# Similarity stage with one norm and pairs in halves, attentions in halves of heads, in an eight-core four-layer transformer kernel

**Profile.** How to read it: one execution, slowest core, us unless ns; L and a number is a source line. 1 busy time by engine, 2 the same in 40 slices (tenths; PEclk the granted TensorE clock), 3 DMA queues, 4 the chain that set the end, 5 groups by cost and what they waited for, 6 DMA issues and landing times.

```text
span 339.1 us, 4866 instructions; the slowest of 8 cores (326.5 to 339.1 us)
## 1 busy us (share of the span) xinstructions
PE 302.1 (89%) x1836; PEld 203.8 (60%) x1844; DVE 160.2 (47%) x383; ACT 117.4 (35%) x278; POOL 40.7 (12%) x57
## 2 busy tenths in 40 slices
PE   5988579999999699799999999897999988998973
PEld 2565368797676325564566576585677776676621
DVE  2487602388772556232141322413886124735475
ACT  2037212124772451322534233242322234840321
POOL 1344991000000200000000000001000000002010
PEclk9999959999999589858999999999799998999998
DMA  7999985149400989706887825740399600000000
GB/s 133 307 325 175 259 280 177 49 111 259 133 2 1 296 193 346 287 13 222 262 256 240 267 97 172 282 163 2 106 275 291 213 0 0 3 0 2 0 3 15
DMA packets 20144, 52.68 MB, mean 155 GB/s; under 512 B 3414, under 2 KB 5816, under 8 KB 19512
## 3 DMA queue, kind: packets, MB, share of 16 engines
q1 hardware_dynamic: 19816, 52.00, 50.9%
q10 hardware_dynamic: 304, 0.36, 0.6%
HBM read 52.22 MB, written 0.13 MB: 154 GB/s over the span
## 4 chain that ended last, share of the span: by engine, by line
PE 71%; DVE 8%; SPq 7%; DMA 5%; ACT 3%; issue 3%; POOL 1%; DVEq 0%; ACTq 0%
PE PS L449 28%; PE PS L1399 8%; SPq L90 6%; DMA ring_fold<-in_x1down 5%; PE PS L857 3%; PE PS L1051 2%; PE PS L1057 2%; PE PS L981 2%; PE PS L944 2%; PE PS L1037 2%; PE PS L1392 2%; PE PS L813 2%; PE PS L1261 2%; PE PS L346 1%; PE PS L1865 1%
## 5 line engine op out<-in xcount | busy, mean ns | idle before, releaser
L449 PE MATMUL PS<-ring_stream,xnT 128*128 128x352 f32 (+1 forms) x136 | 56.0, 558 | 0.0
L449 PEld LDWEIGHTS PS<-ring_stream,xnT 128*128 128x128 f32 x136 | 27.1, 203 | 20.3 <-issue 14.5
L152 POOL TENSOR_TENSOR ln_rstd<-ln_var_eps,consts 128x1 f32<-128x1 f32 x13 | 7.2, 552 | 223.7 <-DVE ln_var_eps L133 190.6
L1399 PE MATMUL PS<-ring_stream,at_PT 128*128 128x256 f32 (+1 forms) x118 | 28.0, 379 | 0.0
L1517 DVE SCALAR_TENSOR_TENSOR f_h<-PS,f_p,f_sg 128x176 f32<-128x176 f32 (+1 forms) x24 | 11.7, 515 | 34.2 <-PE PS L449 34.1
L1865 PE MATMUL PS<-zeros 128*128 128x512 bf16 x69 | 20.3, 403 | 3.1 <-DVE zeros L2080 1.2
L1399 PEld LDWEIGHTS PS<-ring_stream,at_PT 128*128 128x128 f32 (+1 forms) x118 | 21.3, 190 | 2.3
L1436 ACT ACTIVATE f_sg<-PS 128x352 f32<-128x352 f32 (+1 forms) x17 | 8.9, 526 | 34.1 <-PE PS L449 30.3
L128 DVE BATCH_NORM_STATS2 ln_stats<-PS 128x6 f32<-128x256 f32 x10 | 4.3, 432 | 30.3 <-PE PS L1057 12.6
L1172 DVE TENSOR_REDUCE la_nmx<-PS 128x2 f32<-128x514 f32 x16 | 11.1, 691 | 11.5 <-PE PS L981 11.5
L1443 ACT ACTIVATE at_PT<-PS 128x256 f32<-128x256 f32 (+1 forms) x17 | 8.2, 484 | 21.8 <-PE PS L1392 21.8
(11 more groups left out here) (315 smaller groups left out, 564.9 us busy)
## 6 DMA issues: line engine op xcount, KB each, us to landing
ring_stream<-in_f1stream SPq DMA_DIRECT2D x24, 512.0 KB, 5.0
ring_stream<-in_f2stream SPq DMA_DIRECT2D x18, 352.0 KB, 4.4
ring_stream<-in_x1wide SPq DMA_DIRECT2D x8, 448.0 KB, 3.8
ring_stream<-in_f2stream SPq DMA_DIRECT2D x9, 384.0 KB, 4.0
ring_fold<-in_x1down SPq DMA_DIRECT2D x4, 640.0 KB, 14.2
ring_fold<-in_x3down SPq DMA_DIRECT2D x8, 320.0 KB, 6.3
ring_wide<-in_x3wide SPq DMA_DIRECT2D x8, 320.0 KB, 7.3
ring_fold<-in_x3narrow SPq DMA_DIRECT2D x8, 288.0 KB, 7.6
```

The source lines that it names most:

```text
L449: mm = pe.matmul(out, lhsT, rhs, start=(n == 0), stop=(n == len(pairs) - 1))
L1399: mm = pe.matmul(self.total, self.hT[0:cw, n % 2, i, :], w[0:cw, i * D:(i + 1) * D], start=False, stop=(n == self.N - 1 and i == len(self. ...
```

**Starting point.**

| what | value |
|---|---|
| span of the slowest core (core 4), spans of all cores | 339.1 us, 326.5 to 339.1 us |
| mean granted TensorE clock of core 4 | 0.941 |
| TensorE busy, VectorE, ScalarE, GpSimd | 302.1, 160.2, 117.4, 40.7 us |
| HBM read | 52.22 MB |
| x1 ends (first statistics of s1) | 107.42 us |
| s1 and a1 (to the first statistics of f1) | 107.42 to 144.92 us |
| granted clock in 107.4 to 129.8, 129.8 to 144.9 | 0.77, 0.91 |
| DMA share and rate in 129.8 to 144.9 | 0.83, 304 GB/s |
| f1, first statistics to those of x2 | 144.92 to 202.16 us |
| x2 | 202.16 to 217.53 us |
| x3, first statistics to those of a3 | 275.71 to 306.42 us |
| a3 | 306.42 to 321.94 us |

**Computes.**

```python
def _L1_attn_ref(x, gamma, beta, W1, b1, W2, b2, W3, b3, Wqkv, bqkv, Wout, bout):   # 32 heads of 2
    mu, var = jnp.mean(x, -1, keepdims=True), jnp.var(x, -1, keepdims=True)
    xn = (x - mu) * jax.lax.rsqrt(var + LN_EPS) * gamma + beta
    h = jnp.einsum('bsd,fd->bsf', xn, W1)
    pair = jax.nn.relu(h[:, :, None, :] - h[:, None, :, :] + b1)
    pair = jax.nn.relu(jnp.einsum('bijf,gf->bijg', pair, W2) + b2)
    sim = jnp.einsum('bijg,og->bijo', pair, W3)[..., 0] + b3[0]
    sim = sim.at[:, diag, diag].set(0.0)
    _, top_idx = jax.lax.top_k(sim, 3)                       # mask: 0 at the top 3, -inf elsewhere
    q, k, v = jnp.split(jnp.einsum('bsd,ed->bse', xn, Wqkv) + bqkv, 3, axis=-1)
    attn = jax.nn.softmax(heads(q) @ heads(k).T / math.sqrt(2) + mask)
    return x + (attn @ heads(v)) @ Wout.T + bout

x = x + _L1_xattn_ref(_layernorm(x), ctx_512, ...)           # latent attention, 257 keys
x = x + _L1_attn_ref(_layernorm(x), ...)                     # a norm, and a norm again inside
x = x + _L1_ffn_ref(_layernorm(x), ...)                      # 8 experts of 512
x = x + _L2_xattn_ref(_layernorm(x), ctx_512, ...)           # 16 heads of 16
x = x + _L2_attn_ref(_layernorm(x), ...)
x = x + _L2_ffn_ref(_layernorm(x), ...)                      # 16 experts and a shared one
x = x + _L3_xattn_ref(_layernorm(x), ctx_512, ...)
x = x + _L3_attn_ref(_layernorm(x), ...)                     # 16 heads of 16
x = x + _L3_ffn_ref(_layernorm(x), ...)
```

**Patch.** The similarity stage computes mean and variance once: the inverse root of the second norm comes from the first variance ((1+e)v + e*e), and the residual takes its own. ScalarE and VectorE each move one half of the transposed tokens. The pairs are stored as [j, i] in halves of 16, in three buffers rather than two (two of them in memory of a later stage), the fourth batch gets its ReLU on VectorE, and queries and values are computed within the stage. ScalarE copies the keys out of PSUM; VectorE spreads the first sequence's keys and GpSimd the other three. The attentions a1, x2 and a3 run their softmax, transposes, weighing and output transposes in two halves of heads, and their output sum is opened (old sum, residual, biases) ahead of the first transposes. The fold unit of a1.scores is gone, each later point takes the unit before it, and x3.start takes two. The DMA bookings move accordingly.

```diff
-        self.idle = {2: (4, 1, 2), 3: (3, 1, 2)}.get(r, (0, 0, 0))
+        self.idle = {1: (1, 1, 2), 2: (3, 1, 1), 3: (3, 1, 1)}.get(r, (0, 0, 0))
+        self.NP = 1 if r == 0 else 2
+        self.first, self.chain = (0, 0) if r == 0 else (2 * r - 1, 5 * r - 2)
...
-        self.psS = g.PS[:, 1:3, :].rearrange("p k n -> p (k n)")[:, 0:self.SW]
-        self.psT = g.PS[:, 3:5, :].rearrange("p k n -> p (k n)")[:, 0:self.SW]
+        self.PW = self.SW // self.NP
+        self.psS = [g.PS[:, 1 + h, 0:self.PW] for h in range(self.NP)]
+        self.psT = [g.PS[:, 3 + h, 0:self.PW] for h in range(self.NP)]
...
+        self.resid, self.total = resid, g.PS[:, 1, 0:D] if r == 0 else g.PS[:, 0, D:2 * D]
...
+    def scores_tensor(self, pe):
+        g, s = self.g, self.s
+        pe.wait_ge(s["q_kept"], self.r + 1)
+        W = self.HPC * S
         if self.late:
-            mm.then_inc(self.s["scored"], 1)
+            for h, ps in enumerate(self.psS):
+                for b in range(BT):
+                    if h == 0:
+                        pe.wait_ge(*((s["k_spread"], self.k_spreads + 1) if b == 0 else (g.s1.s["spread"], 1 + b)))
+                    pe.matmul(ps[b * S:(b + 1) * S, :], self.qT[:, 0, b * S:(b + 1) * S],
+                              self.Kbd[:, 0, b, h * self.PW:(h + 1) * self.PW], start=True, stop=False)
+            return
+        for m in range(self.FC):
+            pe.wait_ge(s["k_spread"], self.k_spreads + 1 + (m if self.by_part else 0))
+            ps = self.psS[0][:, m * W:(m + 1) * W] if self.NP == 1 else self.psS[m]
+            for b in range(BT):
+                mm = pe.matmul(ps[b * S:(b + 1) * S, :], self.qT[:, m, b * S:(b + 1) * S], self.Kbd[:, m, b, :],
+                               start=False, stop=self.NP == 2 or m == self.FC - 1)
+            if self.NP == 2:
+                mm.then_inc(s["scored"], 1)
+        if self.NP == 1:
+            mm.then_inc(s["scored"], 1)
+    def add_tensor(self, pe):
+        g, w, bias, R = self.g, self.w, self.bias, self.R
+        g.carry(pe, self.total, self.kept, self.resid)
+        if "v" in bias:
+            pe.matmul(self.total, bias["v"][0:R, 0:1].to_broadcast([R, P]), w["o"][0:R, 0, :], start=False, stop=False)
+        if "o" in bias:
+            pe.matmul(self.total, g.ones[0:1, 0:P], bias["o"][0:1, :], start=False, stop=False)
+    def turn_tensor(self, pe, h):
+        pe.wait_ge(self.s["exped"], self.first + h + 1)
+        for c in range(self.PW // P):
+            at = h * self.PW + c * P
+            mm = pe.transpose(self.psT[h][:, c * P:(c + 1) * P], self.sc[:, at:at + P], self.g.ident)
+        mm.then_inc(self.s["turned"], 1)
+    def weigh_tensor(self, pe, h):
+        pe.wait_ge(self.s["p_kept"], self.first + h + 1)
+        V, n = 4 * self.HD, self.PW // P
+        for b in range(BT):
+            for c in range(n):
+                k = h * n + c
+                mm = pe.matmul(self.g.PS[b * S:(b + 1) * S, 2 if h else 5, c * V:(c + 1) * V], self.PT[:, k, b * S:(b + 1) * S],
+                               self.Vbd[:, b, k * V:(k + 1) * V], start=True, stop=True)
+        mm.then_inc(self.s["weighed"], 1)
...
+        self.scores_tensor(pe)
         if self.late:
             self.mask_tensor(pe)
-            g.fill_tensor(pe, self.group + ".scores")
-        else:
-            mm.then_inc(s["scored"], 1)
...
+            self.turn_tensor(pe, 0)
+            self.add_tensor(pe)
+        else:
+            self.add_tensor(pe)
+            g.warm(pe, self.idle[0], 4)
+            self.turn_tensor(pe, 0)
+            self.turn_tensor(pe, 1)
+            g.warm(pe, self.idle[1], 2)
         pe.wait_ge(s["v_spread"], 2 * r + 2)
-        V = 4 * self.HD
-        for b in range(BT):
...
+        for h in range(self.NP):
+            self.weigh_tensor(pe, h)
...
-        if "v" in bias:
-            pe.matmul(self.total, bias["v"][0:R, 0:1].to_broadcast([R, P]), w["o"][0:R, 0, :], start=False, stop=False)
...
+            pe.wait_ge(s["normed"], self.first + (m + 1 if FC == 2 else 2))
+            pe.transpose(g.PS[0:R, 1 + 2 * m, 0:P], self.ao[:, m * R:(m + 1) * R], g.ident).then_inc(s["o_turned"], 1)
         for m in range(FC):
+            pe.wait_ge(s["o_kept"], self.o_parts + m + 1)
...
-        g.fill_scalar(a, self.group + ".queries")
-        g.fill_scalar(a, self.group + ".scores")
...
+        if not self.own:
+            g.fill_scalar(a, self.group + ".scores")
+        for h in range(self.NP):
+            a.wait_ge(s["shifted"], self.first + h + 1)
+            part = self.sc[:, h * self.PW:(h + 1) * self.PW]
+            a.activation(part, part, ACT.Exp).then_inc(s["exped"], 1)
+        n = self.PW // P
+        for h in range(self.NP):
+            a.wait_ge(s["turned"], self.first + h + 1)
+            a.activation(self.PT[:, h * n:(h + 1) * n, :].rearrange("p c n -> p (c n)"), self.psT[h],
+                         ACT.Copy).then_inc(s["p_kept"], 1)
...
+        for h, at in enumerate(heads):
+            v.wait_ge(s["scored"], self.first + h + 1)
+            ps = self.psS[h].rearrange("p (h s) -> p h s", s=S)
+            v.tensor_reduce(self.mx[:, at], ps, AXX, ALU.max).then_inc(s["softmax"], 1)
+            v.wait_ge(s["softmax"], c0 + h + 1)
+            v.tensor_tensor(sc3[:, at, :], ps, self.mx[:, at].unsqueeze(2).to_broadcast([P, HP, S]),
+                            ALU.subtract).then_inc(s["shifted"], 1)
...
+            g.fill_tensor(pe, "x3.start", "early")
...
+        pair = g.scratch("s1_pair", [P, 2, S, 16])
+        self.pair = [pair[:, :, :, :]] + [g.tgv[:, k, :].bitcast(F32).rearrange("p (u j i) -> p u j i", u=2, i=16) for k in range(2)]
...
+        p.wait_ge(g.ln["aggr"], 3 * self.k + 3)
+        p.tensor_tensor(g.ln_rs[:, :], g.ln_ve[:, :], g.mhalf, ALU.pow).then_inc(g.ln["rstd"], 1)
+        p.wait_ge(s["residual"], 1)
+        p.tensor_tensor(self.rs[:, :], self.ve[:, :], g.mhalf, ALU.pow).then_inc(s["residual"], 1)
         g.feed.wait(p, "s1")
-        p.wait_ge(g.la["ab"], 4)
         p.tensor_copy(self.w3[:, :, :].rearrange("p b (r i) -> p (b r) i", i=16),
                       g.w["s1w3"][:, :, :].rearrange("p b r -> p (b r)").unsqueeze(2).to_broadcast([P, 2 * BT * BT, 16])
-                      ).then_inc(self.s["spread"], 1)
-        self.lna.gpsimd(p)
-        self.lnb.gpsimd(p)
+                      ).then_inc(s["spread"], 1)
+    def keys_gpsimd(self, p):
+        g, s = self.g, self.s
+        p.wait_ge(s["kept"], 2)
+        for b in range(1, BT):
+            self.spread_key(p, b).then_inc(s["spread"], 1)
+    def spread_key(self, eng, b):
+        a1 = self.g.a1
+        return eng.tensor_tensor(a1.Kbd[:, 0, b, :].rearrange("p (h s) -> p h s", s=S),
+                                 self.keys[:, b * S:(b + 1) * S].unsqueeze(1).to_broadcast([DC, 32, S]),
+                                 a1.hmask[0:DC, 0:32].unsqueeze(2).to_broadcast([DC, 32, S]), ALU.mult)
...
-        g.fill_tensor(pe, "s1.start")
-        self.lnb.tensor(pe)
-        self.lnb.wait(pe)
+        g.fill_tensor(pe, "s1.first")
+        g.fill_tensor(pe, "s1.second", "early")
+        pe.wait_ge(g.ln["normed"], self.k + 1)
+        for c in range(2):
+            mm = pe.transpose(g.PS[:, 5 - c, 0:P], g.xn[:, c * P:(c + 1) * P], g.ident)
+        mm.then_inc(g.ln["turned"], 1)
+        g.fill_tensor(pe, "s1.second", "late")
+        pe.wait_ge(g.ln["ready"], self.turns)
+        pe.wait_ge(s["residual"], 4)
         accumulate(pe, g.PS[:, 0, 0:P], [(g.w["s1w1"][:, c, :], g.xnT[:, c, :]) for c in range(2)]).then_inc(s["h_product"], 1)
         def middle(b):
-            pe.wait_ge(s["relu"], b + 1)
-            if b >= 2:
-                pe.wait_ge(s["middle_kept"], b - 1)
             for ih in range(2):
+                if b < 3:
+                    pe.wait_ge(s["relu"], 2 * b + ih + 1)
+                else:
+                    pe.wait_ge(s["pairs"], 2 * b + 2 * ih + 2)
+                if b >= 2 and ih == 0:
+                    pe.wait_ge(s["middle_kept"], b - 1)
                 mm = pe.matmul(g.PS[ih * 64:(ih + 1) * 64, 1 + b % 2, :], g.w["s1w2"][:, :],
-                               self.pair[:, b % 2, ih * 16:(ih + 1) * 16, :].rearrange("p i j -> p (i j)"),
-                               start=True, stop=True)
+                               self.pair[b % 3][:, ih, :, :].rearrange("p j i -> p (j i)"), start=True, stop=True)
             mm.then_inc(s["middle"], 1)
         def third(b):
             pe.wait_ge(s["middle_kept"], b + 1)
-            pe.matmul(g.PS[:, 0, :], self.w3[:, b, :], self.g2[:, b % 2, :],
-                      start=(b == 0), stop=(b == BT - 1)).then_inc(s["last"], 1)
+            pe.matmul(g.PS[:, 7, :], self.w3[:, b, :], self.g2[b % 3], start=(b == 0), stop=(b == BT - 1)).then_inc(s["last"], 1)
         g.a1.keys_tensor(pe)
+        pe.wait_ge(s["kept"], 1)
+        g.a1.queries_tensor(pe)
+        g.warm(pe, 2, 3)
         middle(0)
+        g.a1.values_tensor(pe)
```

(141 more changed lines are left out.)

119 lines of the change are left out of this document (43 added, 76 removed).

**Predicted.** Bound by latency along one engine-to-engine chain: 13 us less 1 for queueing, about 1.3 from each other attention, 2.5 back for fold work; net 12, less 1.5 for unseen waits, giving 329.5 us, range 325.5 to 335.

**Outcome.** Faster: a run takes 3.3% less time than it did.

The changed kernel takes 328.81 us (median of 10 runs) where the kernel before takes 340.14 us: a ratio of 0.9665 with an interval of 0.9626 to 0.9705, 11.3 us less. Runs in the slower state are in the medians but not in the ratio. The profiled execution has a span of 323.7 us on its slowest core, core 5. First lines of the page of the changed kernel: the span, the busy times of the engines, and the granted clock in 40 equal slices, in tenths of full speed.

A forecast was written before the change was run, and what follows sets the result against it.

The forecast's parts named there:

- One norm: In the similarity stage, the second statistics start 2.1 us after the first; dropping one norm saves about 2.0 us.
- The pairs: In the similarity stage, three half buffers and one VectorE ReLU leave ScalarE's 8.5 us as bound: 4.5 us less.
- Ranking and scores: From ranking to maxima, queries and scores run beside the ranking: 2 us less, if GpSimd has spread its keys.
- The softmax in halves without its fold unit: In the attention after the similarity stage, halving the softmax and dropping the fold unit gives 1.5 us.
- the copies behind the transposes: In the attention after the similarity stage, the copies after the transposes give 1 us.
- the early bias products: Bias products, 1.9 us from 141.8 to 143.7 us, leave the end of the attention after the similarity stage.
- The expert stage's clock: The first expert stage still begins with some 6 us at granted clock 0.50, so it neither pays nor costs.
- The two other attentions: In layers 2 and 3, halves overlap copies with the weighing of about 1.4 us: about 1.3 us gained each.
- The fold work: A second unit plus copy at layer 3's latent attention and a fuller second expert stage start cost 2.5 us.
- The way to the other side: Weight pieces landing until about 144 us pin the first expert stage, losing the gain ahead: about 340.9 us; slower 0.04.

**Why the prediction was right in its total and wrong in three of its terms.**

The prediction was 329.5 us, and 328.81 us was measured. Its direction was right because the serial chain of the similarity stage and its attention did become shorter. But the total came out through errors that cancelled, and that is luck: the stage gave 7.7 us instead of 12, and 4.7 us came from the expert stage behind it, for which nothing had been counted.

**The main cause of the outcome** is two things. The similarity stage and its attention fell from 37.5 to 29.8 us on the slowest cores (from 36.8 or more to 29.8 over all cores), and the expert stage behind them fell from 57.2 to 52.6 us because its granted clock went from 0.90 to 1.00, which hangs on a few products on zeros in the attention's waits. Smaller: the attention of layer 2 fell from 15.4 to 13.6 us, that of layer 3 from 15.5 to 15.0, and the latent attention of layer 3 rose from 30.7 to 32.3.

**The clock in the similarity stage** had no term in the sum. In the kernel before the granted clock was 0.52 in the first 7.4 us of the pairs and 0.66 in the last 4 us of the attention, and in the changed kernel it is 1.00 throughout. With six products on zeros as its only change the old kernel took 35.2 to 37.1 us for both instead of 36.8 to 37.5, so the clock at the attention's end is worth about 1 us of the 7.7. What it is worth among the pairs no run isolates.

**One norm** was put at 2.0 us. From the stage's first statistics to its first pair the kernel took 4.5 us instead of 7.2, so 2.7 us: the transposed tokens are also moved by two engines at once, and the first products ran at the full clock rather than at half (0.71 us instead of 1.22).

**The pairs** were to gain 4.5 us, with ScalarE's own work of 8.5 us as the bound (12.75 less 8.5 would be 4.25). This step failed: from the first pair to the ranking the kernel took 14.75 us instead of 12.75, 2.0 us more. In the changed kernel GpSimd spreads keys while VectorE makes pairs, and the two exclude each other. Three VectorE instructions of 0.68 us took 2.40 us each, 1.7 us of waiting apiece, beside three GpSimd ones of 2.1 to 2.35 us, which take 1.90 us where nothing is in their way. With GpSimd held back until the pairs were done, every pair half took 0.68 us, in the same memory, and the whole stage 27.3 us; with all keys spread by VectorE it took 27.3 us too. So the transfer to GpSimd costs 2.5 us and relieves nobody. The Trainium skill, page "SBUF — State Buffer", section "SBUF: two separate sides", says that a VectorE instruction with two inputs in SBUF contends with a GpSimd instruction that reads SBUF, and that whichever of the two comes first keeps the shared ports for its whole length. The trace agrees: a wait of 1.7 us is most of one GpSimd instruction of 1.90 us.

Even without that collision the stretch took 12.3 us and not the predicted 8.5, because the bound is TensorE, not ScalarE: with GpSimd held back TensorE was busy for all of the 10.16 us from the first similarity product to the last, and ScalarE for 5.41. The value products, 2.0 us, had been put into this stretch, where the kernel before had made them under the ranking. With them taken out again the stretch took 10.6 us, but the whole stage 28.2 us instead of 27.3, because the values then stood ahead of the transposes and the scores waited for GpSimd's keys.

**Ranking and scores** were put at 2 us and gave 2.4 (3.05 instead of 5.49 us from the ranking to the maxima). **The softmax in halves without its fold unit, the copies behind the transposes and the early bias products** were put at 1.5, 1 and 1.9 us and gave 4.6 together (from the maxima to the end of the attention 7.5 instead of 12.1 us). These sizes came out, but not by these causes alone: the last two products, which did not change, took 0.70 us together instead of 1.22 because of the clock.

**The expert stage's clock** was said neither to pay nor to cost. This step failed, as it took for granted that the stage would begin at half clock as before: there its first ten microseconds ran at 0.50, and in the changed kernel it ran at 1.00 throughout. The cause is mainly a few products on zeros that the change puts into the waits of the attention ahead. With them (and two in the similarity stage) taken out, the clock fell to 0.50 at the attention's end, the expert stage went back to 56.4 to 57.6 us on seven of eight cores, and the kernel to 332.27 us. With six such products as the only change, the old kernel had a 52.5 or 52.6 us expert stage on six cores and took 337.28 us instead of 340.45. Shorter waits alone gave nothing there: without the products the changed kernel's expert stage stood as the old one's, seven cores over 56 us and one near 53.7. That two cores still lost their clock in the old kernel with products, and none in the changed kernel or in its three variants that kept them, suggests that shorter waits help the products to hold it; this rests on one traced execution of each. In the similarity stage the clock held at 1.00 on every core without any warming product, most likely through the shorter waits.

**The two other attentions** were put at 1.3 us each. The one of layer 2 gave 1.8 us, the one of layer 3 only 0.5. In both, 0.7 us of the gain is the weighing itself (0.69 us instead of 1.4) and not an overlap. In layer 3 the term failed: the exponentials were done at 301.03 and the transposes began at 302.84. Between them stand the opening of the sum (1.2 us), which the change puts there, and three products on zeros, which stood there before too. Opening the sum early pays where TensorE is idle by then, not where it arrives late. This is read from the trace alone; no run reversed that order.

**The fold work** moved to later points was put at 2.5 us and cost 2.4 at equal clock. In layer 3's latent attention, where two units now stand with a copy between them and one stood before, it was 1.6 us: 29.1 us before and 30.7 after on cores at 1.00. The fuller unit at the start of the second expert stage cost 0.8 us, 40.55 before and 41.31 after, again at 1.00. On the slowest cores that does not show, because the clock there was 0.96 before (41.48 us) and 1.00 after (41.32). The latent attention's clock moves too: in the changed kernel three cores kept 1.00 (30.6 or 30.7 us), three had 0.95 (32.3) and two 0.90 (33.8). Why the clock moves in these two stages is not shown.

**The way to the other side**, that the expert stage would wait for its first pieces, did not occur: TensorE was busy for 52.23 of its 52.55 us. The 340.9 us named for this case don't follow from the prediction's own terms: 340.0 less 2.6 for the two attentions plus 2.5 for the fold work is 339.9.

**What to carry to other kernels.**

Before work is given to GpSimd as the engine that is free, look at what VectorE runs at that moment: if both read SBUF with two inputs, each VectorE instruction can wait for most of a GpSimd one (0.68 us became 2.40), and the move can cost more than it takes away. When a stretch is freed of one engine, add up every engine's work in the new stretch, with what was moved in, before naming the next bound. A stage in which TensorE is busy throughout has a price that is set in the waits of the stage ahead: a handful of products on zeros there saved about 4.7 us of clock on a core, and since the slowest core counts, they must hold on all of them. And what moved work costs is read between cores at the same granted clock: 0.8 us of it was hidden here by a clock that had become better.

**What was not expected of the hardware.**

The clock fell to 0.50 without any long wait: in the changed kernel without its warming products the waits of TensorE in the last 3 us before the fall were 0.57 us and less, with TensorE busy for 1.57 of 2.00 us and then 0.72 of 1.00.

The weighing of layer 2's attention took 0.69 us instead of 1.41 for the same 32 instructions, at a granted clock of 1.00 both times, once it ran in two halves of heads. Layer 3's took 0.69 instead of 1.40. In halves, the next product goes to another group of 32 partitions after two products instead of four, and the second half to another bank of PSUM. Whether either is the reason was not tried.
